# GNN chain on one core: a bound on the adjacency scatters, their pacing wait on the move ahead, and two steps of the first pass in another order

## The chip, the cores and the metric

One core of one Trainium2 chip runs the whole chain in one launch. The metric is device microseconds of that core, the median of several executions. Besides, one execution was profiled; its rows are shown below.

## What is computed

Four graph layers run one behind another on 12,500 nodes of 32 features and 200,000 edges (`src`, and `dst` in ascending order), each followed by a residual add and a layer norm:

```python
x = _layernorm(x + _L0_gnn_ref(x, edge_index, edge_weight1, edge_attr_3, edge_attr_5, W))
x = _layernorm(x + _L1_gnn_ref(src, dst, x, ...))   # 2 Chebyshev steps, then attention
x = _layernorm(x + _L2_gnn_ref(x, src, dst, edge_attr_3, edge_attr_10, edge_weight, ...))
x = _layernorm(x + _L3_gnn_ref(x, edge_index))      # segment_sum(x[src], dst)
```

Each of the two Chebyshev layers applies `segment_sum((f * dinv)[src], dst) * dinv` twice, and L3 applies `segment_sum(x[src], dst)` once. These five sums go over the same edges.

## The kernel before

**Adjacency cells.** For the five sums the kernel writes the graph once into HBM as a table `adj` of one-byte cells and multiplies with it on TensorE ("dense pass"). The edges lie as 128 partitions by T = 1568 columns. `scatter_cells` (L789 to L805) issues one indirect DMA of POOL (GpSimd) per column t, which writes 128 cells. `cells_of_edges` (L1056, on DVE, VectorE) makes the cell index and the worth of each edge; an edge that repeats an earlier pair is sent to a cell of its own in a SPARE region behind the CELLS that the passes read. 28 groups of 56 columns (GRP) make the chunks; `chunk_landed` (L779) waits until a chunk has landed and raises `scattered`. In the chunks of `PACED` (0 to 5 and 20 to 27, L92) scatter n waits until scatter n−2 has landed (L797); that wait stands directly ahead of the DMA and belongs to it.

The 1568 scatters lie in three places on POOL's queue: t = 0 to 335 (HEAD) at the end of `l0_pass` (L996), behind the 1568 gathers of L0; t = 336 to 359 in the norm stage behind it (L1330); t = 360 to 1567 in the first dense pass, cheb0a.

**Beside HEAD.** In `l0_pass` PE (TensorE) counts the degrees of the nodes: 112 groups, each of one-hots by DVE (`one_hots`, L1051, two buffers, "lo" and "hi") and 14 matmuls with 14 weight loads (`degrees`, L1217). They come behind the last chunk of L0's own arithmetic. DVE waits for a buffer until the group that used it is counted. The block of `l0_pass` (L932) ends when all engines are done.

**A dense pass** (`dense_pass`, L589) sums over 126 chunks of 128 cell columns in 11 rounds of 12 (the last of 6). The first 28 chunks are the overflow blocks: rows for edges of nodes that have many. Round OV_R = 2 holds the last of them (chunks 24 to 27) and first node chunks; rounds 3 to 10 are nodes alone. SP (SyncE) loads a round in 14 slices into a ring of four slots (`cell_load`, L579); PE runs 84 matmuls per slice (L657) and raises `cells_used`; DVE adds up the parts (L724).

In the first pass the rounds go in the order `AS_READY`: before the change [0, 3, 4, 5, 6, 7, 1, 8, 9, 2, 10]. Ahead of each round SP waits until `scattered` shows that the chunks which that round needs are in (L622).

Once OV_R is done: DVE evicts it (L724), ACT (ScalarE) writes the block sums `over` to HBM (L672) and reads them back turned (L674), DVE adds them to the excess sums, scans them (L751 to L755) and raises `over_summed`. POOL then scatters the 56 columns of `ov_rows` (L700, "burst" below), ACT loads them back (L676), PE makes seven crossing sums (`cross`, L637), in this pass behind the last round, and DVE adds all and finishes the nodes (L734, L1392). The next pass starts from its result.

The excess sums need 56 bounded indirect gathers of POOL (L691), of rows that the overflow blocks didn't take. In the first pass they lie between t = 1119 and t = 1120. In the other passes gathers and burst are throttled, two per slice that PE has used (L690, L699).

Of the kernel before, what the change touches and what calls it, by code (L numbers as in the profile page):

```python
# [21 lines left out]
I32 = mybir.dt.int32  # L22
U8 = mybir.dt.uint8
F8 = mybir.dt.float8e3
ALU = mybir.AluOpType
# [3 lines left out]
P = 128  # L29
# [9 lines left out]
HL, HR = 2 * GRP, GRP  # L39
# [25 lines left out]
def gnn_kernel(nc, x, src, dst, emb_t, attr3, attr5, edge_w, edge_w1, l0_w, lam, cheb_w, cheb_b,  # L65
               gat_ws, gat_bs, gat_wd, gat_bd, gat_attn, w1, w2, out):
    NJ = x.shape[1]
    T = src.shape[1]
    ROWS = P * NJ
    EP = P * T  # L70
# [9 lines left out]
    CHUNKS = BT + NJ  # L80
    ROUNDS = [list(range(c, min(c + RC, CHUNKS))) for c in range(0, CHUNKS, RC)]
    CELLS = CHUNKS * P * ROWS
    SPARE = -(-CELLS // 2 ** 18) * 2 ** 18
    assert EP <= 2 ** 18
    LAST_W = len(ROUNDS[-1])
    LAST_C = ROUNDS[-1][0]
    assert NJ % RUN == 0 and all((c * 171) >> 11 == c // RC for c in range(CHUNKS))
# [3 lines left out]
    HEAD, NEXT, PAUSE = 6 * GRP, 6 * GRP + 24, (BT - 8) * GRP  # L91
# [7 lines left out]
    with top:  # L99
        def keep(name, shape, dt=F32):  # L100
            return top.enter_context(nc.sbuf_tensor(name, shape, dt))
# [3 lines left out]
        def signal(name):  # L105
            sem = top.enter_context(nc.semaphore(name))
            level[id(sem)] = 0
            return sem

        def at(sem, count):  # L110
            return level[id(sem)] + count
# [11 lines left out]
        start_rows = nc.dram_tensor("start_rows", [EP, D], F32).ap()  # L123
        hidden = nc.dram_tensor("hidden", [P, T, 16], F32).ap()
        unit = nc.dram_tensor("unit", [P, T // C_MSG, 3, C_MSG], F32).ap()
        adj = nc.dram_tensor("adj", [SPARE + EP, 1], U8).ap()
        adj_flat = adj.rearrange("n a -> (n a)")
        ov_rows = nc.dram_tensor("ov_rows", [ROWS, D], F32).ap()
        over_rows = nc.dram_tensor("over_rows", [P * BT, D], F32).ap()
# [26 lines left out]
        sq = keep("sq", [P, NJ, D])  # L156
# [13 lines left out]

        key = spread[:, 0:TX].bitcast(I32)
        own_cell = sq[:].rearrange("p j f -> p (j f)")[:, 0:T].bitcast(I32)
        spare = sq[:].rearrange("p j f -> p (j f)")[:, T:2 * T].bitcast(I32)
        repeat = agg[:, 0:T // 2].bitcast(BF16)
        later = agg[:, T // 2:T].bitcast(BF16)
        equal = agg[:, T:T + (T + GRP) // 2].bitcast(BF16)
# [12 lines left out]
        keys_made = signal("keys_made")  # L189
# [375 lines left out]
        N_R = len(ROUNDS)  # L565
        SLICES = NJ // RUN
        PASS_LOADS = N_R * SLICES
        OV_R = (BT - 1) // RC
        PLAIN = list(range(N_R))
        by_node = PLAIN[OV_R + 1:N_R - 1]  # L570
        AS_READY = [0, *by_node[:5], *range(1, OV_R), *by_node[5:], OV_R, N_R - 1]
        assert sorted(AS_READY) == PLAIN
        N_DYN = len(by_node)
        DYN0 = RC * (OV_R + 2) - 1 - BT
# [14 lines left out]
        def dense_pass(tag, number, table_sb, back, cells, finish, more=False, normed=None, scatters=None):  # L589

            LOAD0 = number * PASS_LOADS
            OV_END = BT - OV_R * RC
            ORDER = AS_READY if scatters else PLAIN
            BACK = N_R if scatters else OV_R + 4
# [4 lines left out]
            with ExitStack() as st:  # L599
# [12 lines left out]
                with nc.Block() as block:  # L612
# [68 lines left out]
                    @block.gpsimd  # L681
                    def _(pool):
                        if scatters:
                            cell, worth = scatters
                            scatter_cells(pool, cell, worth, NEXT, PAUSE)
                        pool.wait_ge(rows_out, at(rows_out, 16))
                        pool.wait_ge(sums_blank, at(sums_blank, 1))
                        for t in range(NS):
                            if t and t % 2 == 0 and not scatters:
                                pool.wait_ge(cells_used, LOAD0 + t // 2)  # L690
                            pool.indirect_dma_start(out=sums[:, t, :], out_offset=None, in_=dense_rows,  # L691
                                                    in_offset=bass.IndirectOffsetOnAxis(ap=extra_i[:, t:t + 1], axis=0),
                                                    bounds_check=ROWS - 1, oob_is_err=False).then_inc(extra_in, 16)
                        if scatters:
                            scatter_cells(pool, cell, worth, PAUSE, T)
                        pool.wait_ge(over_summed, at(over_summed, 1))
                        for t in range(NS):
                            if t and t % 2 == 0 and not scatters:
                                pool.wait_ge(cells_used, LOAD0 + (OV_R + 1) * SLICES + t // 2)  # L699
                            pool.indirect_dma_start(out=ov_rows, out_offset=bass.IndirectOffsetOnAxis(ap=orow_i[:, t:t + 1], axis=0),  # L700
                                                    in_=sums[:, t, :], in_offset=None, bounds_check=ROWS - 1,
                                                    oob_is_err=False).then_inc(over_out, 16)
# [86 lines left out]
        def scatter_cells(pool, cell, worth, first, last):  # L789

            for t in range(first, last):
                c = t // GRP
                if c in PACED:
                    n = PACED.index(c) * GRP + t % GRP
                    done = paced_out[n % 2]
                    if n >= 2:
                        pool.wait_ge(done, 16 * (n // 2))  # L797
                else:
                    done = adj_out[UNPACED.index(c) % 2]
                pool.indirect_dma_start(out=adj, out_offset=bass.IndirectOffsetOnAxis(ap=cell[:, t:t + 1], axis=0),  # L800
                                        in_=worth[:, t:t + 1].bitcast(U8), in_offset=None).then_inc(done, 16)
                if c and t % GRP == (2 if c in PACED and c - 1 in PACED else GRP - 1):
                    chunk_landed(pool, c - 1)
            if last == T:
                chunk_landed(pool, BT - 1)  # L805

        def l0_pass(lo_f, hi_f, cell, worth):
# [11 lines left out]
            with ExitStack() as st:  # L819
# [66 lines left out]
                n = T // CH // 2  # L886
                n_chunks = T // CH
                FILL = CELLS // P // n_chunks
                REP = 12
                assert FILL * P * n_chunks == CELLS and FILL % REP == 0 and FILL // REP <= CH * D * 4  # L890
                blank = zeros[:].bitcast(U8)[:, 0:FILL // REP].rearrange("p (a n) -> p a n", a=1).to_broadcast([P, REP, FILL // REP])
                adj_fill = adj_flat[0:CELLS].rearrange("(p c a n) -> p c a n", p=P, c=n_chunks, a=REP)
                assert GRP == 2 * n_chunks
                wcol = stat[:].rearrange("p j f -> p (j f)")[:, 0:24]
                flat_rows = rows[1][:].rearrange("p t f -> p (t f)")
# [36 lines left out]
                with nc.Block() as block:  # L932
# [48 lines left out]
                    @block.gpsimd  # L981
                    def _(pool):
                        nc.gpsimd.memset(wd[:], 0.0)
                        nc.gpsimd.memset(zeros[:], 0.0).then_inc(s_pool, 1)
                        nc.gpsimd.memset(zero_b[:], 0.0)
                        nc.gpsimd.iota(spare, [[1, T]], base=0, channel_multiplier=T)
                        nc.gpsimd.affine_select(out=lower[:], in_=ones[:], compare_op=ALU.is_ge, fill=0.0,
                                                base=0, pattern=[[1, P]], channel_multiplier=-1).then_inc(s_pool, 1)
                        for c in range(n_chunks):
                            b = c % 2  # L990
                            pool.wait_ge(loaded[b], at(loaded[b], 64 * (c // 2 + 1)))
                            for t in range(CH):
                                row_gather(pool, rows[b][:, t, :], table_l0, idx[b][:, t:t + 1]).then_inc(gathered[b], 16)
                        pool.wait_ge(adj_zero, 16 * n_chunks)
                        pool.wait_ge(cells_turned, 32)
                        scatter_cells(pool, cell, worth, 0, HEAD)  # L996

                    @block.vector
                    def _(v):
                        V = nc.vector  # L1000
# [55 lines left out]
                        def cells_of_edges(link):  # L1056

                            link(V.tensor_scalar(equal[:, 0:T], repeat, float(CAP - 1), 1.0, ALU.min, ALU.add))
                            link(V.tensor_scalar(own_worth[:], equal[:, 0:T], 0.25, None, ALU.mult, saturate=False))
                            own = key[:, HL:HL + T]  # L1060
                            link(V.tensor_scalar(own_cell, later, 1.0, -1.0, ALU.min, ALU.mult))
                            link(V.tensor_scalar(own, own, 2, None, ALU.logical_shift_left))
                            link(V.tensor_scalar(own, own, 2, None, ALU.logical_shift_right))
                            link(V.tensor_scalar(spare, spare, SPARE, None, ALU.bitwise_or))
                            link(V.tensor_tensor(spare, spare, own, ALU.bitwise_xor))
                            link(V.tensor_tensor(spare, spare, own_cell, ALU.bitwise_and))
                            V.tensor_tensor(own_cell, spare, own, ALU.bitwise_xor).then_inc(keys_made, 1)

                        def one_chunk(c, b, times, first=False, last=False):
                            link, count = chain(v, s_v, start + c * LINKS)  # L1070
# [40 lines left out]
                        link, count = chain(v, s_v, start + before)  # L1111
# [1387 lines left out]
        with ExitStack() as edges:  # L2499
            cell = edges.enter_context(nc.sbuf_tensor("cell", [P, T], I32))  # L2500
            worth = edges.enter_context(nc.sbuf_tensor("worth", [P, T], F8))
# [6 lines left out]
            with ExitStack() as st:  # L2508
# [6 lines left out]
                for r, x0 in enumerate((x_cur, h)):  # L2515
                    dense_pass(f"cheb{r}a", 2 * r, sq, back, cells, step_finish(x0, x1, back), more=True,
                               scatters=None if r else (cell, worth))
# [55 lines left out]
```

## Time and profile before

| what | us |
|---|---|
| median of 3 runs (lowest, highest) | 13905.08 (13892.36, 14013.36) |
| the profiled execution, run | 14046.1 |
| the profiled execution, span | 14044.4 |
| busy in it: POOL | 7935.3 |
| busy in it: PE matmul, PE weight load | 5640.9, 5052.7 |
| busy in it: DVE | 5165.7 |
| busy in it: ACT | 2179.9 |

Engines are named PE (matmul), PEld (PE's weight load), DVE, ACT, POOL and SP; a trailing q (POOLq, ACTq, SPq) is an engine's sequencer, which issues DMAs, moves and waits. All times in rows are microseconds from the span's start unless marked ns. L800 is line 800 of the kernel before.

### The profile page before, as it was taken

The numbers are of one execution on the slowest core, as the hardware profiler recorded it, in microseconds if no ns is written. First come the engines' busy times: TensorE is split into PE (matmuls) and PEld (weight loads), VectorE is DVE, ScalarE is ACT, GpSimd is POOL, SyncE is SP. The second block draws the span as 40 slices with busy tenths as digits, with TensorE's granted clock in tenths as the row PEclk, the third lists the DMA queues.
The fourth block names the chain that finished last, engine by engine and source line by source line (L and its number), as shares of the span: only waits on it lengthen the run. The fifth ranks groups of instructions, "written<-read, shape, count | busy, mean of one in ns | idle before, by whom it ended". The sixth has DMA issues, their size and how long they took to land. (4 is left out here: it accounts for less than half of the span.)

```text
span 14044.4 us, 188013 instructions
## 1 busy us (share of the span) xinstructions
PE 5640.9 (40%) x81726; PEld 5052.7 (36%) x81726; DVE 5165.7 (37%) x5510; ACT 2179.9 (16%) x3067; POOL 7935.3 (57%) x7343
## 2 busy tenths in 40 slices
PE   1000000030000059688889200000006999996669
PEld 0000000020000059688888100000005788885568
DVE  4554543191000000201011122222315999996711
ACT  0111110000000000000000111111113555553300
POOL 5777777607777720311120577777676777775130
PEclk5555555555555579898999555555557999998889
DMA  4554542000000059687888111111111111111169
GB/s 167 168 182 163 181 162 88 0 2 9 16 4 8 4 194 350 251 318 277 323 309 322 30 40 34 39 34 39 29 25 21 40 40 40 40 40 31 34 248 337
DMA packets 533467, 1628.65 MB, mean 116 GB/s; under 512 B 249113, under 2 KB 331537, under 8 KB 441169
## 3 DMA queue, kind: packets, MB, share of 16 engines
q1 hardware_dynamic: 260992, 1373.93, 26.6%
q0 software_dynamic: 234368, 154.18, 6.2%
q10 hardware_dynamic: 37328, 88.94, 1.7%
q8 instruction: 639, 10.47, 0.3%
q14 instruction: 140, 1.14, 0.0%
HBM read 1265.79 MB, written 355.70 MB: 115 GB/s over the span
## 5 line engine op out<-in xcount | busy, mean ns | idle before, releaser
L223 POOL DMA_INDIRECT z_l<-table,idx_l x1568 | 1917.6, 1223 | 596.6 <-issue 489.9
L223 POOL DMA_INDIRECT g_l<-table_l,idx_l x1568 | 1661.5, 1060 | 523.0 <-issue 514.9
L800 POOL DMA_INDIRECT adj<-worth,cell x1568 | 1651.6, 1053 | 521.3 <-issue 496.5
L223 POOL DMA_INDIRECT g_gat<-table,idx_gat x1568 | 1620.4, 1033 | 562.6 <-issue 544.9
L2125 PE MATMUL p_t<-prod,ident 128*128 128x192 f32 x9464 | 1761.2, 336 | 162.2 <-ACT agg L2187 81.8
L2125 PEld LDWEIGHTS p_t<-prod,ident 128*128 128x128 f32 x9464 | 1546.4, 193 | 234.0 <-issue 173.1
L657 PE MATMUL acc_cheb0a<-parts_cheb0a,cells_cheb 128*128 128x96 bf16 x12348 | 629.9, 208 | 1765.1 <-issue 1760.1
L657 PEld LDWEIGHTS acc_cheb0a<-parts_cheb0a,cells_cheb 128*128 128x128 fp8e3 x12348 | 561.6, 99 | 1834.6 <-issue 1828.6
L1213 PE MATMUL p_h<-wd,emb_s 80*128 80x128 f32 x392 | 104.2, 444 | 2028.0 <-DMA emb_s<-in_emb_t 926.4
L1787 PE MATMUL pr<-diag,ones 128*128 128x256 f32 x2 | 1.2, 714 | 2231.8 <-DVE diag L1805 2231.8
L2394 DVE TENSOR_TENSOR prod<-p_t,h_l 128x768 f32<-128x768 f32 x784 | 744.3, 949 | 330.4 <-remote 181.8
L1213 PEld LDWEIGHTS p_h<-wd,emb_s 80*128 80x128 f32 x392 | 87.8, 327 | 2044.2 <-issue 1806.3
L1787 PEld LDWEIGHTS pr<-diag,ones 128*128 128x128 f32 x2 | 0.5, 310 | 2232.1 <-DVE diag L1805 2232.1
L539 ACT ACTIVATE xt_mix<-pt_mix 128x384 f32<-128x384 f32 (+3 forms) x75 | 31.5, 420 | 4587.3 <-PE pt_mix L516 4493.9
L2397 DVE TENSOR_TENSOR prod<-p_t,xv 128x768 f32<-128x768 f32 x784 | 742.8, 947 | 0.0
L724 DVE TENSOR_REDUCE over_cheb0a<-acc_cheb0a 128x384 f32<-128x1152 f32 (+1 forms) x3 | 3.3, 1091 | 1883.9 <-PE acc_cheb0a L657 1883.9
L223 POOL DMA_INDIRECT agg<-scanned_rows,end_i x196 | 200.2, 1021 | 801.8 <-POOLq L932 393.0
L657 PE MATMUL acc_l<-parts_l,cells_l 128*128 128x96 bf16 x12348 | 553.5, 207 | 123.1 <-issue 73.8
L657 PEld LDWEIGHTS acc_l<-parts_l,cells_l 128*128 128x128 fp8e3 x12348 | 537.5, 98 | 143.1 <-issue 137.9
L657 PE MATMUL acc_cheb0b<-parts_cheb0b,cells_cheb 128*128 128x96 bf16 x12348 | 551.7, 207 | 82.6 <-issue 65.8
L657 PE MATMUL acc_cheb1b<-parts_cheb1b,cells_cheb 128*128 128x96 bf16 x12348 | 555.6, 207 | 70.8 <-issue 56.6
L657 PE MATMUL acc_cheb1a<-parts_cheb1a,cells_cheb 128*128 128x96 bf16 x12348 | 549.9, 207 | 70.5 <-issue 56.6
(474 smaller groups left out, 11339.2 us busy)
## 6 DMA issues: line engine op xcount, KB each, us to landing
cells_cheb<-adj SPq DMA_DIRECT2D x560, 1344.0 KB
adj<-zeros SPq DMA_DIRECT2D x28, 7056.0 KB
cells_l<-adj SPq DMA_DIRECT2D x140, 1344.0 KB
cells_cheb<-adj SPq DMA_DIRECT2D x56, 672.0 KB
gat_rows<-prod_gat ACTq DMA_DIRECT2D x28, 952.0 KB
g_l<-table_l,idx_l POOLq DMA_INDIRECT x1568
start_rows<-zeros SPq DMA_DIRECT2D x28, 896.0 KB
scanned_rows<-msg_l ACTq DMA_DIRECT2D x28, 896.0 KB
```

The lines of the kernel that those rows point to most:

```text
L223: return pool.indirect_dma_start(out=dest, out_offset=None, in_=table_ap, in_offset=bass.IndirectOffsetOnAxis(ap=index, axis=0))
L539: nc.scalar.activation(xt[g % 2][0:nj * D, 0:n_srcs * P], pt[g % 2][0:nj * D, 0:n_srcs * P], ACT.Copy).then_inc(s_xt, 1)
L657: last = nc.tensor.matmul(acc[t % 2][:, c // HELD, h * 3 * D:(h + 1) * 3 * D], cells[n % SLOTS][:, (i * m + c) * P:(i * m + c + 1) * P], m ...
L724: last = V.tensor_reduce(dest[:, first:first + k * m, :].rearrange("p (b c) f -> p b (c f)", c=m), acc[i % 2][:, b:b + k, 0:m * 3 * D].rea ...
L800: pool.indirect_dma_start(out=adj, out_offset=bass.IndirectOffsetOnAxis(ap=cell[:, t:t + 1], axis=0), in_=worth[:, t:t + 1].bitcast(U8), i ...
L1213: last = nc.tensor.matmul(p_h[:, g * P:(g + 1) * P], emb_s[b][:, (g0 + g) * P:(g0 + g + 1) * P], wd[:], start=True, stop=True)
L1787: nc.tensor.matmul(pr[:].rearrange("p a q -> p (a q)"), ones[:], diag[:].rearrange("p a q -> p (a q)"), start=True, stop=True).then_inc(s_ ...
L2125: last = nc.tensor.matmul(p_sum6, ident[:], prod[prod_buffer(b, q)][:, :, k, :], start=(k == 0), stop=(k == kept - 1))
L2394: V.tensor_tensor(into[:, :, :, 0:24], scalar_pair(k).rearrange("p t (k f) -> p t k f", k=16), h_b, ALU.mult)
L2397: V.tensor_tensor(into.rearrange("p t u (i w) -> p (t u) i w", w=M)[:, :, 3:6, :], w_uw, x_ui, ALU.mult).then_inc(t_used, 1)
```

## The change

Scatters: `adj` shrinks to CELLS. A repeat now gets bit 28 set in its index, which lies out of bounds, and each scatter carries `bounds_check=CELLS - 1, oob_is_err=False`, so that its cell is not written. A DMA with a bound is preceded on POOL's queue by a MOVE of the bound into a register, and the pacing wait, which stands ahead, now sits on that MOVE. `cells_of_edges` takes six DVE operations instead of nine; the iota that filled `spare` goes.

First pass: the scatters from t = 360 to the last run in one go, and the 56 excess gathers come behind them. `AS_READY` becomes [0, 3, 4, 5, 6, 7, 1, 8, 2, 9, 10]: OV_R goes ahead of the last but one node round.

```diff
-        adj = nc.dram_tensor("adj", [SPARE + EP, 1], U8).ap()
+        adj = nc.dram_tensor("adj", [CELLS, 1], U8).ap()
...
-        AS_READY = [0, *by_node[:5], *range(1, OV_R), *by_node[5:], OV_R, N_R - 1]
+        AS_READY = [0, *by_node[:5], *range(1, OV_R), *by_node[5:-1], OV_R, by_node[-1], N_R - 1]
...
-                            scatter_cells(pool, cell, worth, NEXT, PAUSE)
+                            scatter_cells(pool, cell, worth, NEXT, T)
                         pool.wait_ge(rows_out, at(rows_out, 16))
                         pool.wait_ge(sums_blank, at(sums_blank, 1))
                         for t in range(NS):
...
-                        if scatters:
-                            scatter_cells(pool, cell, worth, PAUSE, T)
                         pool.wait_ge(over_summed, at(over_summed, 1))
...
                 pool.indirect_dma_start(out=adj, out_offset=bass.IndirectOffsetOnAxis(ap=cell[:, t:t + 1], axis=0),
-                                        in_=worth[:, t:t + 1].bitcast(U8), in_offset=None).then_inc(done, 16)
+                                        in_=worth[:, t:t + 1].bitcast(U8), in_offset=None, bounds_check=CELLS - 1,
+                                        oob_is_err=False).then_inc(done, 16)
...
-                        nc.gpsimd.iota(spare, [[1, T]], base=0, channel_multiplier=T)
...
-                            own = key[:, HL:HL + T]
-                            link(V.tensor_scalar(own_cell, later, 1.0, -1.0, ALU.min, ALU.mult))
-                            link(V.tensor_scalar(own, own, 2, None, ALU.logical_shift_left))
-                            link(V.tensor_scalar(own, own, 2, None, ALU.logical_shift_right))
-                            link(V.tensor_scalar(spare, spare, SPARE, None, ALU.bitwise_or))
-                            link(V.tensor_tensor(spare, spare, own, ALU.bitwise_xor))
-                            link(V.tensor_tensor(spare, spare, own_cell, ALU.bitwise_and))
-                            V.tensor_tensor(own_cell, spare, own, ALU.bitwise_xor).then_inc(keys_made, 1)
+                            link(V.tensor_scalar(own_cell, later, 1.0, float(2 ** 28), ALU.min, ALU.mult))
+                            link(V.tensor_tensor(own_cell, own_cell, key[:, HL:HL + T], ALU.bitwise_or))
+                            link(V.tensor_scalar(own_cell, own_cell, 2, None, ALU.logical_shift_left))
+                            V.tensor_scalar(own_cell, own_cell, 2, None, ALU.logical_shift_right).then_inc(keys_made, 1)
```

## Rows read from the trace of the kernel before

**Rows 1.** Groups by line and form, POOL: names, count | busy us, mean ns | idle before, releasers

```profile
L800 POOL DMA_INDIRECT adj<-worth,cell x1568 | 1651.6, 1053 | 521.3 <-issue 496.5 <-DMA adj<-worth,cell 15.0 <-POOLq L1324 9.8
...
L986 POOL IOTA sq<- 128x1568 int32 x1 | 1.4, 1432 | 0.0
```

**Rows 2.** One line's instructions, L800 and L1051: ns min/median/max, first to last start

```profile
L800 POOL DMA_INDIRECT adj<-worth,cell x1568: 967/1096/2892, 2279.7 to 5051.9; - x196
...
L1051 DVE TENSOR_TENSOR lo<-p_sv,lo_f x112: 2010/2010/2026, 2313.7 to 3102.8; 128x1792 bf16<-128x1792 f32 x112
```

**Rows 3.** Windows: from:to, length, busy (x instructions) by engine, PE clock, DMA share, GB/s

```profile
2280.00:2742.00 462.00, 17.22 (x182) 14.43 (x182) 75.34 (x49) 5.17 (x2) 352.02 (x335) 0.50 0.04 5
2770.00:3109.00 339.00, 130.01 (x1373) 108.90 (x1373) 338.36 (x198) 0.00 (x0) 0.00 (x0) 0.50 0.00 1
4338.00:4426.00 88.00, 7.65 (x32) 3.23 (x31) 0.00 (x0) 0.00 (x0) 68.51 (x63) 0.50 0.02 0
4426.00:5053.00 627.00, 53.54 (x224) 23.47 (x224) 0.00 (x0) 0.00 (x0) 472.52 (x449) 0.50 0.04 7
5053.00:5081.00 28.00, 3.85 (x23) 2.08 (x24) 0.00 (x0) 0.00 (x0) 0.00 (x0) 0.50 0.00 0
5081.00:5630.00 549.00, 515.24 (x11839) 509.22 (x11836) 24.25 (x46) 0.00 (x0) 1.26 (x1) 0.99 0.95 354
```

**Rows 4.** Timeline of DVE in HEAD: start, duration, engine, line, operation, [idle before]

```profile
2408.64 2.02 DVE L1051 TENSOR_TENSOR lo<-p_sv,lo_f 128x1792 bf16<-128x1792 f32 x1 [35.68 <-issue]
2410.58 1.58 DVE L1051 TENSOR_TENSOR hi<-p_sv,hi_f 128x1372 bf16<-128x1372 f32 x1
```

**Rows 5.** Timeline of the first pass, the end of its scatters

```profile
5041.07 0.24 PE L657 MATMUL acc_cheb0a<-parts_cheb0a,cells_cheb 128*128 128x96 bf16 x1 [2.56 <-issue]
...
5042.47 0.10 PEld L657 LDWEIGHTS acc_cheb0a<-parts_cheb0a,cells_cheb 128*128 128x128 fp8e3 x1 [2.69 <-issue]
...
5051.85 1.10 POOL L800 DMA_INDIRECT adj<-worth,cell  x1 [0.30 <-issue]
```

**Rows 6.** Windows of the second pass, cheb0b: a burst, and throttled gathers (last row)

```profile
5965.00:5970.00 5.00, 4.39 (x104) 4.25 (x102) 4.97 (x11) 0.00 (x0) 2.53 (x1) 1.00 0.94 380
...
5990.00:6010.00 20.00, 3.56 (x16) 1.44 (x15) 0.00 (x0) 0.00 (x0) 15.13 (x16) 0.50 0.07 19
...
6020.00:6050.00 30.00, 27.55 (x614) 26.39 (x612) 0.00 (x0) 0.00 (x0) 14.24 (x15) 1.00 0.94 338
```

**Rows 7.** Timeline of POOL: its first work behind HEAD

```profile
3136.20 4.24 POOL L223 DMA_INDIRECT agg<-scanned_rows,end_i  x1 [393.00 <-POOLq L932]
```

**Rows 8.** One line's instructions, L700, 5620 to 5636: ns min/median/max, first to last start

```profile
L700 POOLq MOVE  x11: 29/29/29, 5628.0 to 5635.9; - x11
L700 POOL DMA_INDIRECT ov_rows<-sums_cheb0a,orow_i x4: 983/989/3541, 5628.7 to 5635.2; - x4
```

**Rows 9.** One line's instructions, L787: the wait for the last scatter's landing

```profile
L787 POOLq EVENT_SEMAPHORE  x1: 1389/1389/1389, 5052.7 to 5052.7; - x1
```

**Rows 10.** Timeline of POOL: early HEAD scatters

```profile
2282.27 0.97 POOL L800 DMA_INDIRECT adj<-worth,cell  x1 [0.30 <-issue]
...
2287.37 0.97 POOL L800 DMA_INDIRECT adj<-worth,cell  x1 [0.31 <-issue]
```

**Rows 11.** Timeline of the first pass, its end

```profile
5545.26 1.36 DVE L724 TENSOR_REDUCE agg<-acc_cheb0a 128x384 f32<-128x1152 f32 x1 [51.35 <-PE acc_cheb0a L657]
5599.94 0.56 DVE L724 TENSOR_REDUCE over_cheb0a<-acc_cheb0a 128x128 f32<-128x384 f32 x1 [53.32 <-PE acc_cheb0a L657]
...
5628.74 3.54 POOL L700 DMA_INDIRECT ov_rows<-sums_cheb0a,orow_i  x1 [575.79 <-DVE sums_cheb0a L755]
...
5711.24 0.62 DVE L734 TENSOR_TENSOR back<-back,crossed_cheb0a 128x448 f32<-128x448 f32 x1 [79.10 <-DMA back<-ov_rows]
```

**Rows 12.** DMA issues, cheb0b: engine, operation, count, KB, median us to landing

```profile
over_rows<-over_cheb0b ACTq DMA_DIRECT2D x1, 448.0 KB, 34.1
```

**Rows 13.** Timeline of DVE in L0, behind the cell indices

```profile
2280.94 1.55 DVE L1023 TENSOR_TENSOR term<-g_l,p_sv 128x1344 f32<-128x1344 f32 x1 [29.90 <-DMA g_l<-table_l,idx_l]
```

More of the change, by code:

```diff
@@ L82, in gnn_kernel @@
     CELLS = CHUNKS * P * ROWS
-    SPARE = -(-CELLS // 2 ** 18) * 2 ** 18
-    assert EP <= 2 ** 18
     LAST_W = len(ROUNDS[-1])
@@ L172, in gnn_kernel @@
         own_cell = sq[:].rearrange("p j f -> p (j f)")[:, 0:T].bitcast(I32)
-        spare = sq[:].rearrange("p j f -> p (j f)")[:, T:2 * T].bitcast(I32)
         repeat = agg[:, 0:T // 2].bitcast(BF16)
@@ L891, in l0_pass @@
                 blank = zeros[:].bitcast(U8)[:, 0:FILL // REP].rearrange("p (a n) -> p a n", a=1).to_broadcast([P, REP, FILL // REP])
-                adj_fill = adj_flat[0:CELLS].rearrange("(p c a n) -> p c a n", p=P, c=n_chunks, a=REP)
+                adj_fill = adj_flat.rearrange("(p c a n) -> p c a n", p=P, c=n_chunks, a=REP)
                 assert GRP == 2 * n_chunks
```

## The prediction

> **What bounds the kernel now.** I read the page's slices first: PE is idle in most of them, and where it is idle POOL issues indirect DMAs. The groups by line say which: 1568 scatters of L800 are on POOL between 2279.7 and 5051.9, 1.096 us each at the median [rows 2], and 496.5 us of "issue" gaps lie ahead of them [rows 1], 0.30 us for most: one starts every 1.40 us. The pacing waits on them, which sit on the DMA itself, cost only 15.0 us in all [rows 1]: as they stand they hold back nothing.
>
> The stretches show what the scatters do to others. In the HEAD stretch (t < 336) POOL issues 335 DMAs in 462 us, 1.38 us each, and PE runs 182 matmuls, 13 groups of 14 of the degree count; right behind, with POOL silent, it runs 1373 matmuls, 98 groups, in 339 us: 3.46 us a group [rows 3]. In between, DVE's next one-hot waits 35.68 us, which with its own 2.0 and 1.6 us is one group per 39.2 us, or 1.40 us for each of its 14 weight loads and 14 matmuls [rows 2, 4]. The same shows in the pass: PE alternates a matmul and a weight load, each 1.40 us behind the other (2.56 and 2.69 us idle on its two rows), while POOL keeps that beat [rows 5]. In the last 627 us of scattering the pass gets 224 matmuls done; in the 549 us after it 11,839 [rows 3]. So while POOL issues back to back at 1.40 us, PE gets one instruction per POOL DMA. I call it the freeze. It is a matter of rate: in the second pass a burst of scatters brings PE from 104 matmuls in 5 us to 16 in 20 us, yet with one gather per 2 us (15 in 30 us) PE does 614 matmuls and 612 loads in the same 30 us [rows 6].
>
> So the freeze costs twice: in HEAD it pushes 339 us of degrees behind the scatters (POOL's next work starts at 3136.20, after 393.00 us of waiting for the block's end [rows 7]), and in the first pass it pushes nearly all matmuls behind them. There POOL's own work, not PE's, sets when the 549 us begin.
>
> **The change, part by part.** *Bound and hold.* A bounded indirect DMA is preceded by a MOVE on POOL's queue (29 ns at L700), and the DMA starts 0.7 us after it: 5628.0 to 5628.7 [rows 8]. The MOVE itself costs nothing where POOL is saturated: the 56 bounded gathers of L691 and 7 unbounded scatters around them take 88 us, 1.40 us each as all others [rows 3]. What counts is that the pacing wait now sits on the MOVE, so the DMA behind it isn't yet in POOL's queue when the landing is seen. A landing: the last scatter starts at 5051.85, the wait for it begins at 5052.7 and lasts 1.389 us, to 5054.1, 2.2 us after the start [rows 5, 9]. With two in flight, scatter n starts 2.2 + 0.7 us after n−2 did: one per 1.45 us. Bounds: without any cost of the hold 1.275 us, the cadence of the first free scatters (2282.27 to 2287.37 in four steps [rows 10]); at the upper end 1.50 us, if landings grow by a tenth. I take 1.445 us, since two rows make it up. That is just above the 1.40 us at which the freeze holds, and the rest is left to PE. How much PE gets in it: in [rows 6] 15 gathers of 1.40 us leave 9 us of the 30 for 1226 instructions, at most 7.3 ns each.
>
> The Trainium skill, "Perfetto Trace Analysis", section "DMA Instruction — SWDGE (GPSIMD)", says that a DMA's wait sits in a wait queue while the sequencer goes on to the next instruction; the 15.0 us of pacing waits agree, and by this rule a wait moved onto the MOVE holds the sequencer where it did not before.
>
> *HEAD.* Degrees begin at 2313.7 [rows 2] and the scatters now end at 2279.7 + 336 × 1.445 = 2765 instead of 2742: +23 us. Each scatter leaves 0.045 us, so a group of 28 PE instructions (28 × 7.3 = 0.20 us) takes 4.6 scatters, 6.6 us: 68 groups by 2765, the other 44 at 3.46 us until 2917 instead of 3109: −192 us. With 1.47 us a scatter it is 0.07 us, 4.3 us a group: 102 groups by 2774, the rest until 2809: −300. Since 7.3 ns is a ceiling (PE ran unhindered there), I take −250. The far ends are 0 (cadence stays at or under 1.40) and −340 (all degrees lie under the scatters, 2769).
>
> *Paced scatters of the pass* (448, t ≥ 1120). POOL takes 448 × 0.045 = 20 us longer. But here 760 unpaced scatters come first, and PE's arrears show: after the last scatter PE still crawls for 28 us, 23 matmuls [rows 3]. 20 us of slack pays down most of that, and PE gains hardly a round ahead: +20 − 20 = 0. Ends: +31 (1.47, nothing paid), and −70: no arrears, 31 us of slack / 7.3 ns = 4250 instructions = 2125 matmuls, 99 us at 549 us per 11,839, less 31.
>
> *Gathers moved behind the scatters.* The 56 gathers and their 7 neighbours hold 88 us at 4338 with 32 matmuls of PE [rows 3]; behind the scatters they hold the same time in the same freeze. `scattered` rises 75 us earlier, but SP and PE can't use it until POOL is silent: 0. If PE were free in them, 75 us of matmuls would be gained; nothing in a 1.3 to 1.4 us cadence speaks for that.
>
> *Round of the last blocks one place earlier.* Before: evicted at 5599.94, burst of 56 scatters from 5628.74, first cross sum on DVE at 5711.24 [rows 11]; PE has nothing left in the burst. After: evicted where its neighbour was, 5545.26. The block sums now go out while the ring loads: 34.1 us as in the second pass [rows 12], with about 17 us for the way back and DVE's sums over_summed comes at 5597. The burst (56 × 1.29 = 72 us) runs to 5669, but 32 us of matmuls are still ahead of PE. [rows 6] show that a burst freezes PE after some 10 us, so some 20 us are left until the burst is done: rounds end at 5696, cross sums at 5699 instead of 5711: −12. Ends: 0 (all arrears paid after it) and −32 (no freeze, back load landed at 5679).
>
> *DVE and POOL in L0.* Three fewer DVE operations and an iota of 1.43 us [rows 1]. DVE waits 29.90 us for the last gather right after them [rows 13], which hides them; if that cover went, the change would gain more, not less. The iota lies ahead of the first gather: −1.
>
> Sum: −250 + 0 + 0 − 12 − 1 = −263 us on the profiled execution (span 14044.4, run 14046.1). That is 141 us above the median of 13905.08, for which no view gives a reason; I take the step from the median: **13642 us**.
>
> **The rivals.** *A, the hold doesn't reach the freeze.* If landings under load are seen earlier than the 2.2 us of the lone last scatter, or the MOVE's 0.7 us overlaps, the cadence is 1.40 or below and the beat is still POOL's. Speaks for it: only 0.045 us separate the two. Against: 1.389 us of waiting were seen after the last issue, so it is not early. Then only the tail and the iota remain: 13905 − 13 = 13892.
> The Trainium skill, "DMA: Bandwidth & Descriptors", section "Anatomy of one DMA — SWDGE (gpsimd) path", gives a fixed 2.0 us per such DMA; with the 0.7 us of the row that estimate is 1.35 us per scatter, under 1.40, and the sum would be that of rival A. The trace has 2.2 us, which decides.
>
> *B, the hold costs more than it frees* (slower). If each held scatter also loses the 0.30 us gap or the queue must refill, the cadence is 1.70 us: 784 × 0.30 = +235 us of POOL. In the pass it is paid in full unless PE runs ahead. It decides from 1.58 us on (784 × 0.18 = 141 us) if PE gains nothing in return. For it: POOL's span sets the pass. Against: at 2 us per gather PE ran free [rows 6], so a slow POOL gives back degrees. 13905 + 235 − 13 = 14127.
>
> *C, both stretches come free*: HEAD −340, paced scatters −70, tail −32, −1: 13462. For it: 7.3 ns is a ceiling. Against: the arrears of 28 us.
>
> **How the numbers follow.** Forecast 0.46 (its own range 13500 to 13760), A 0.36, B 0.08, C 0.10. The range reaches to C's end and past A's: 13450 to 13930; outside it lie B and a little of A and C. One per cent, 139 us, is about what a measurement of this kernel can tell from no change. Faster by more: the forecast and C, less the part of the forecast that falls short, 0.54; within: A and that part, 0.38; slower: B, 0.08.
>
> **What would show it.** In the profile after: the HEAD scatters' beat (1.43 to 1.50 and the degrees' one-hots every 4 to 8 us: right; 1.40 and 39 us: A; over 1.6: B). POOL's idle time after HEAD should fall from 393 us to about 120. The paced stretch of the pass should show few more matmuls than 224. The gathers' place should change no PE count. In the tail, the burst should begin near 5597 on the old scale, with PE frozen in its second half. I am wrong if the freeze isn't set by POOL's rate but by something that a bound alters (descriptors that are no longer written for repeats, or a bounded issue itself), or if it goes altogether.

## The result, and the profile after

The changed kernel takes 13632.34 us (median of 10 runs, 13486.04 to 13682.97); the kernel before, run beside it, 13993.36 us. The ratio is 0.9732, with a 95% interval of 0.9682 to 0.9781. The profiled execution has a span of 13597.1 us.

The time is 10 us from the forecast, and the step is not: 263 us were forecast from the 13905.08 us of three runs; ten runs of the kernel before have a median of 13993.36, 25 later runs one of 13959.47, so that the change brings 327 to 361 us.

The stages of the two profiles place it (first starts on POOL, in us of each span; a second profile of the changed kernel, run later, beside them):

| start of | before | after | after, second profile |
|---|---|---|---|
| first scatter of HEAD | 2279.7 | 2277.9 | 2277.6 |
| POOL's next work behind HEAD | 3136.2 | 2910.1 | 2910.4 |
| scatter t = 360 (first pass) | 3306.5 | 3081.3 | 3081.2 |
| scatter t = 1120 | 4426.5 | 4140.0 | 4141.8 |
| last scatter | 5051.9 | 5062.7 | 5060.8 |
| burst of `ov_rows` | 5628.7 | 5250.3 | 5227.8 |
| next pass's first gather | 5744.5 | 5384.2 | 5382.1 |
| span | 14044.4 | 13597.1 | 13662.9 |

HEAD gives 226 us, the first pass another 134: 360 us by the start of the next pass, within 2 us in the second profile. What is left of the 447 us between the spans lies behind it, in code that the change doesn't touch. That rest takes 8299.9 us before, and 8144 to 8410 in the profiles below, with no relation to the edits; I count the 360. One of these profiles, that of hold_all, is of an execution slower than its other runs (13916.1 us beside 13699.34 to 13876.36).

The groups by line of the changed kernel, POOL (columns as in [rows 1]; L795 is the scatter):

```profile
L795 POOL DMA_INDIRECT adj<-worth,cell x1568 | 1541.7, 983 | 996.2 <-issue 667.3 <-DMA adj<-worth,cell 319.1 <-POOLq L1315 9.9
```

The pacing waits now cost 319.1 us instead of 15.0, but nearly all of it falls in the pass, beside PE's loads. In HEAD the hold shows mainly in longer gaps between two DMAs (POOL's waits from 2270 to 2860, us in total, times, longest; the kernel before, then the changed one):

```profile
POOL adj L800 <- issue: 107.6, 334, 2.7
POOL adj L800 <- DMA adj<-worth,cell: 2.8, 2, 2.0
```
```profile
POOL adj L795 <- issue: 165.6, 323, 4.3
POOL adj L795 <- DMA adj<-worth,cell: 19.0, 13, 2.5
```

From its first start to its last, HEAD's 336 scatters take 513.0 us (2277.9 to 2790.9) instead of 462.4 (2279.7 to 2742.1): 1.53 us each instead of 1.38. POOL's idle time behind HEAD answers to [rows 7] (timeline):

```profile
2910.12 4.24 POOL L220 DMA_INDIRECT agg<-scanned_rows,end_i  x1 [118.24 <-POOLq L928]
```

393.00 us have become 118.24. The degrees in between, DVE's one-hots in HEAD (timeline; [rows 4]):

```profile
2407.14 2.02 DVE L1046 TENSOR_TENSOR lo<-p_sv,lo_f 128x1792 bf16<-128x1792 f32 x1 [35.68 <-remote]
...
2484.16 2.02 DVE L1046 TENSOR_TENSOR lo<-p_sv,lo_f 128x1792 bf16<-128x1792 f32 x1 [34.30 <-remote]
...
2519.33 2.02 DVE L1046 TENSOR_TENSOR lo<-p_sv,lo_f 128x1792 bf16<-128x1792 f32 x1 [3.56 <-remote]
...
2551.38 2.01 DVE L1046 TENSOR_TENSOR lo<-p_sv,lo_f 128x1792 bf16<-128x1792 f32 x1
```

For 200 us of held scatters nothing changes: 39 us a group as before. Then, within 50 us, the wait is gone, and DVE runs without a gap though POOL still scatters. The paced part of the first pass does the same (windows as in [rows 3], with PE, PEld, DVE, ACT and POOL in this order; followed by the tail):

```profile
4140.00:4216.00 76.00, 6.67 (x28) 2.78 (x27) 0.00 (x0) 0.00 (x0) 50.00 (x51) 0.50 0.02 0
4216.00:4500.00 284.00, 241.60 (x5359) 233.09 (x5360) 5.43 (x4) 0.00 (x0) 84.41 (x87) 0.94 0.85 311
4500.00:4640.00 140.00, 12.14 (x260) 11.15 (x256) 1.36 (x1) 0.00 (x0) 88.31 (x90) 0.56 0.06 15
...
5066.00:5140.00 74.00, 15.40 (x122) 10.12 (x123) 0.00 (x0) 0.00 (x0) 55.35 (x56) 0.52 0.26 93
5140.00:5250.00 110.00, 100.90 (x2256) 99.21 (x2257) 10.46 (x37) 0.00 (x0) 0.28 (x1) 0.95 0.86 317
5250.00:5326.00 76.00, 17.85 (x220) 11.80 (x217) 4.26 (x2) 0.00 (x0) 57.60 (x56) 0.57 0.20 57
5326.00:5350.00 24.00, 18.30 (x348) 17.52 (x348) 0.08 (x1) 0.00 (x0) 0.00 (x0) 0.78 0.88 302
```

76 us of the old beat with 28 matmuls, then 5359 matmuls in 284 us at a granted clock of 0.94 (0.50 where PE is frozen), while POOL falls to 87 scatters, 3.26 us each. From 4500 on PE has caught up and waits for chunks (SP waits 134.3 us of these 140 for the next one), and POOL is back at 1.56 us a scatter. The last three rows are the tail: free rounds, then the burst with 220 matmuls in 76 us, then the rest of the rounds. POOL's timeline shows the held beat with PE frozen and with PE running:

```profile
4214.72 0.98 POOL L795 DMA_INDIRECT adj<-worth,cell  x1 [0.65 <-issue]
4216.02 0.98 POOL L795 DMA_INDIRECT adj<-worth,cell  x1 [0.32 <-issue]
4217.65 0.98 POOL L795 DMA_INDIRECT adj<-worth,cell  x1 [0.66 <-issue]
...
4476.02 0.98 POOL L795 DMA_INDIRECT adj<-worth,cell  x1 [4.65 <-DMA adj<-worth,cell]
4477.43 0.98 POOL L795 DMA_INDIRECT adj<-worth,cell  x1 [0.43 <-issue]
4484.21 0.98 POOL L795 DMA_INDIRECT adj<-worth,cell  x1 [5.79 <-DMA adj<-worth,cell]
```

Two scatters take 2.93 us, 1.465 each, in the first; 8.2 us in the second, where the landing is late beside the ring's loads.

### The profile page after: what moved, and what is told of

The parts are those of the page before. It is cut to its first block and busy times, and to the rows that moved or that the text cites. A ratio compares the mean times of both kernels' runs of the same rounds, so it can differ in the third digit from the quotient of the medians.

```text
span 13597.1 us, 189577 instructions
## 1 busy us (share of the span) xinstructions
PE 5626.3 (41%) x81726; PEld 5057.5 (37%) x81726; DVE 5161.8 (38%) x5507; ACT 2179.7 (16%) x3067; POOL 7820.2 (58%) x7342
## 5 line engine op out<-in xcount | busy, mean ns | idle before, releaser
L795 POOL DMA_INDIRECT adj<-worth,cell x1568 | 1541.7, 983 | 996.2 <-issue 667.3
L654 PEld LDWEIGHTS acc_cheb1b<-parts_cheb1b,cells_cheb 128*128 128x128 fp8e3 x12348 | 537.4, 98 | 90.0 <-issue 85.4
```

Source lines behind the costliest of these rows:

```text
L654: last = nc.tensor.matmul(acc[t % 2][:, c // HELD, h * 3 * D:(h + 1) * 3 * D], cells[n % SLOTS][:, (i * m + c) * P:(i * m + c + 1) * P], m ...
```

## The experiments

Theories, before the runs. **Hold**: the wait on the sequencer keeps POOL above 1.40 us per DMA, and that alone frees PE. **Bound**: the bounded form, or the repeats that are no longer written, frees it. **Order**: the two moves shorten the pass. Each run was timed beside the kernel before, whose median was 13903.69 to 14073.64 us from one group of runs to the next, so ratios are compared, and stages of the profiles (first starts on POOL, us of the span). The last column counts PE's matmuls from scatter t = 1120 to the last one:

| kernel | ratio, 95% interval | behind HEAD | last scatter | next pass | matmuls beside t ≥ 1120 |
|---|---|---|---|---|---|
| before | 1 | 3136.2 | 5051.9 | 5744.5 | 223 |
| changed | 0.9732 (0.9682 to 0.9781) | 2910.1 | 5062.7 | 5384.2 | 9169 |
| order_only | 0.9988 (0.9957 to 1.0019) | 3136.0 | 4974.3 | 5736.7 | 224 |
| hold_only | 1.0019 (0.9983 to 1.0056) | 3135.5 | 5051.2 | 5745.2 | 223 |
| no_pacing | 0.9985 (0.9954 to 1.0016) | 3135.7 | 4990.3 | 5726.4 | 226 |
| bound_only | 0.9756 (0.9691 to 0.9820) | 2932.9 | 5164.1 | 5428.3 | 9141 |
| hold_sem | 0.9786 (0.9715 to 0.9858) | 2880.9 | 5092.9 | 5356.6 | 9142 |
| hold_head | 0.9865 (0.9793 to 0.9938) | 2912.6 | 4763.6 | 5512.2 | 227 |
| hold_all | 0.9825 (0.9730 to 0.9920) | 2935.8 | 5182.2 | 5504.1 | 4704 |
| tail_held | 0.9771 (0.9694 to 0.9849) | 2930.3 | 5080.9 | 5387.5 | 9169 |
| depth3 | 0.9987 (0.9950 to 1.0025) | 3136.6 | 4991.5 | 5733.5 | 225 |
| drain_head | 0.9692 (0.9637 to 0.9746) | 2838.0 | 4986.2 | 5308.8 | 9169 |
| changed, again | 0.9760 (0.9719 to 0.9801) | 2910.4 | 5060.8 | 5382.1 | 9169 |
| var_depth | 0.9668 (0.9639 to 0.9697) | 2830.1 | 4972.0 | 5293.9 | 9161 |

### The moves alone: order_only

```diff
+        AS_READY = [0, *by_node[:5], *range(1, OV_R), *by_node[5:-1], OV_R, by_node[-1], N_R - 1]
+                            scatter_cells(pool, cell, worth, NEXT, T)
-                            scatter_cells(pool, cell, worth, PAUSE, T)
```

> The two moves of the first pass alone (gathers behind the scatters, OV_R one place earlier), scatters as before. Hold theory (the pacing wait on the move lets PE go): nothing in HEAD, next POOL work behind it again near 3136, the paced scatters again at 1.40 us with under 300 matmuls of PE; the pass ends some 12 us earlier, total 0 to -30 us against the kernel before. Order theory (the moves made the first pass shorter): the pass ends some 130 us earlier, total -130.

HEAD is unchanged, and the pass ends 8 us earlier. Its tail (timeline; [rows 11]):

```profile
5576.91 3.55 POOL L698 DMA_INDIRECT ov_rows<-sums_cheb0a,orow_i  x1 [523.50 <-DVE sums_cheb0a L753]
```
```profile
5702.29 1.74 PE L640 MATMUL crossed_cheb0a<-spread,ocross_lo 128*128 128x448 f32 x4
```
```profile
5703.48 0.62 DVE L732 TENSOR_TENSOR back<-back,crossed_cheb0a 128x448 f32<-128x448 f32 x1 [0.17 <-DVE agg L722]
```

The burst comes 52 us earlier than 5628.74, yet DVE adds the first crossing sum at 5703.48 instead of 5711.24: in the burst PE gets 206 matmuls done in 75 us, and its rounds end at 5702, behind the burst. The order theory falls.

### Bound and hold without the moves: bound_only

The changed kernel with `AS_READY` and the gathers' place of before.

> Bound, cell indices and held scatters alone, gathers and rounds in the order of before. Hold theory: HEAD -226 us and PE released some 80 us into the paced scatters, total -330 to -370 us against the kernel before, within 30 us of the changed kernel. Order theory: HEAD -226 alone, total about -230.

Most of the gain is there: the next pass begins 316 us earlier than before, 44 later than in the changed kernel. Of these 44, 23 lie in HEAD, where the two kernels don't differ (the five profiles with this HEAD and the second one of the changed kernel go on between 2910.1 and 2935.8), and 21 behind t = 360: 2324.4 us to the next pass (3103.9 to 5428.3) against 2302.9.

### A hold without the bound: hold_only and hold_sem

```diff
                         pool.wait_ge(done, 16 * (n // 2))
+                        pool.reg_mov(held_reg, 1)     # hold_only
+                        pool.sem_inc(held, 1)         # hold_sem
```

> The kernel before with one move of a constant into a POOL register behind each pacing wait, so that the wait sits on the move; no bound, cells and orders as before. Hold theory: same as bound_only, 1.45 us per held scatter, HEAD -226, total -330 to -370. Bound theory (the bounded DMA form, or repeats that are no longer written, frees PE): as the kernel before, 1.40 us per scatter, 0 us.

> The kernel before with an increment of an unused semaphore behind each pacing wait, an instruction of POOL's sequencer that carries the wait; no bound, cells and orders as before. Hold theory: held scatters at 1.45 to 1.5 us, next POOL work behind HEAD some 226 us earlier, PE released in the paced scatters of the pass, total -300 to -370 against the kernel before, as bound_only. Theory that the hold needs the bounded form too: 1.40 us per scatter, degrees one group per 39 us, total 0.

hold_only tells nothing of the hold: nobody reads the register, its profile holds no move ahead of the scatters, and its waits cost 17.7 us, as before. It is a repeat of the kernel before and shows how far that repeats: 5745.2 against 5744.5 at the next pass. hold_sem has the increments (groups by line, then windows in HEAD and in the pass):

```profile
L802 POOL DMA_INDIRECT adj<-worth,cell x1568 | 1585.5, 1011 | 938.7 <-issue 606.1 <-DMA adj<-worth,cell 322.8 <-POOLq L1326 9.8
```
```profile
2400.00:2500.00 100.00, 6.63 (x70) 5.55 (x70) 20.32 (x12) 0.00 (x0) 63.34 (x66) 0.50 0.02 0
2500.00:2700.00 200.00, 76.85 (x812) 64.36 (x812) 199.19 (x117) 0.00 (x0) 124.65 (x130) 0.50 0.02 1
...
4172.00:4440.00 268.00, 22.95 (x96) 9.94 (x95) 0.00 (x0) 0.00 (x0) 171.40 (x177) 0.50 0.03 5
4440.00:4800.00 360.00, 308.19 (x6820) 297.42 (x6821) 8.15 (x6) 0.00 (x0) 110.54 (x114) 0.93 0.84 312
```

One scatter per 1.55 us in HEAD (2284.3 to 2802.9), PE free in both stretches, the next pass at 5356.6: the hold alone does it, with no bound and no move. The bound costs little: the scatters t = 360 to 1119, unpaced, take 1040.2 us here (first start 3051.9, last 4092.1), 1056.4 in bound_only (3103.9 to 4160.3) and 1045.5 in no_pacing (3306.4 to 4351.9), so 0.007 to 0.021 us more for each bounded one.

The Trainium skill, "Perfetto Trace Analysis", section "DMA Instruction — SWDGE (GPSIMD)", puts a DMA's own wait into a wait queue behind which the sequencer goes on; the two runs agree: with the same wait HEAD's scatters start every 1.38 us where it stands ahead of the DMA (hold_only, 2278.9 to 2741.4) and every 1.55 us where it stands on an instruction of the sequencer (hold_sem).

### Bound without a hold: no_pacing

```diff
-    PACED = [*range(HEAD // GRP), *range(PAUSE // GRP, BT)]
+    PACED = []
```

> The changed kernel with no pacing at all (PACED empty, all chunks counted as the unpaced ones): bound and both moves stay, nothing is held. Hold theory: PE gets one instruction per scatter throughout, degrees run behind HEAD, time as the kernel before or up to 30 us less. Bound theory: as the changed kernel, -360.

PE is frozen throughout; POOL issues one bounded scatter per 1.39 us in HEAD. The bound theory falls.

### The rate: depth3

The changed kernel with three paced scatters in flight; the wait sits on the move as there.

```diff
-                    if n >= 2:
-                        pool.wait_ge(done, 16 * (n // 2))
+                    if n >= 3:
+                        pool.wait_ge(done, 16 * (n // 3))
```

> The changed kernel with three paced scatters in flight instead of two; the wait still sits on the move. Rate theory (PE is free only while POOL issues slower than one per 1.40 us): three in flight allow one scatter per (2.2 + 0.7) / 3 = 0.97 us, so POOL is back at 1.28 to 1.40 us; degrees one group per 39 us, PE frozen to the last scatter, times of no_pacing: 0 to -30 us against the kernel before. Theory that any stop of POOL's sequencer frees PE: as the changed kernel, -330 to -370.

Windows in HEAD and in the paced part:

```profile
2340.00:2740.00 400.00, 13.24 (x140) 11.10 (x140) 35.18 (x20) 0.00 (x0) 308.52 (x288) 0.50 0.02 0
4130.00:4700.00 570.00, 51.14 (x216) 21.94 (x215) 0.00 (x0) 0.00 (x0) 411.95 (x418) 0.50 0.03 5
```

288 scatters in 400 us, 1.39 us each, and 10 groups of degrees; PE is as frozen as before. The sequencer is held here too: in HEAD a move runs 1.8 us ahead of the start of its DMA (median), against 9.5 us in no_pacing and 0.8 us in the changed kernel. So holding the sequencer is not enough by itself; what counts is what it leaves on POOL: at 1.40 us per scatter and less PE stays frozen, at the held 1.53 us it comes free, though not at once. The rate and the number in flight change together here. That the rate is what matters is argued; var_depth below speaks for it (three in flight at 2.2 us, PE free). In no run here is POOL slower by other means than a wait of its sequencer.

### Each stretch for itself: hold_head

```diff
-    PACED = [*range(HEAD // GRP), *range(PAUSE // GRP, BT)]
+    PACED = [*range(HEAD // GRP)]
```

> The changed kernel with only chunks 0 to 5 paced; the last eight chunks of the pass are bounded and unpaced. If the two stretches add up: HEAD -226 us, the pass as with the moves alone (PE frozen to the last scatter, -10 to -20 us), total -235 to -250 against the kernel before and some 110 to 120 us above the changed kernel. If the pass gained from something else than its held scatters: within 30 us of the changed kernel.

HEAD keeps its gain (2912.6), and the paced part is back at 227 matmuls. From t = 360 to the next pass it takes 2428.3 us (3083.9 to 5512.2), the changed kernel 2302.9: the held last eight chunks are worth 125 us.

The groups by line of this kernel hold a warning:

```profile
L795 POOL DMA_INDIRECT adj<-worth,cell x1568 | 1543.5, 984 | 694.4 <-issue 667.2 <-DMA adj<-worth,cell 17.4 <-POOLq L1315 9.9
```

Its waits on landings come to 17.4 us, hardly more than the 15.0 of the kernel before, though HEAD is held and PE comes free in it. The sum of these waits doesn't tell whether a hold works; the time from start to start does (1.54 us in HEAD, 2282.7 to 2797.6).

### More of it: hold_all and tail_held

```diff
+    PACED = list(range(BT))                                                        # hold_all
+                                pool.wait_ge(paced_out[t % 2], PACED_ALL + 16 * (t // 2))   # tail_held, gathers; the burst likewise
```

> The changed kernel with all 28 chunks paced and held. Rate theory (a held POOL leaves PE its instructions wherever rounds are ready): PE runs rounds from about 100 us into the pass instead of 650, the scatters t 360 to 1119 take 1.46 us (+55 us) plus what PE's ring loads cost them, and that cost (297 us in the paced stretch of the changed kernel) moves forward with the rounds: total -20 to +60 against the changed kernel. If release needs the few in flight of the last chunks alone: PE stays frozen until t 1120, +55.

> The changed kernel with the 56 excess gathers and the 56 scatters of ov_rows of the first pass held two in flight too. Rate theory: PE is no longer frozen in either burst, OV_R is done some 50 us sooner after the last scatter, PE's rounds end before the burst, first cross sum 30 us earlier, total -30 against the changed kernel. Rival: beside PE's ring loads each held pair takes 6 to 8 us as in the paced stretch, the gathers need 100 us and more, over_summed comes later: 0 to +60.

hold_all frees PE early, as the rate theory says: PE's first matmuls of the pass come at 3588.5, and as many lie ahead of t = 1120 as beside the scatters behind it (windows):

```profile
3560.00:4382.00 822.00, 223.58 (x4704) 215.31 (x4704) 5.43 (x4) 0.00 (x0) 452.44 (x462) 0.63 0.26 95
4382.00:5182.00 800.00, 213.47 (x4704) 208.22 (x4704) 5.43 (x4) 0.00 (x0) 438.59 (x447) 0.64 0.27 97
```

But the last scatter comes no earlier, since POOL pays 1.78 us a scatter from 3560 on, and the expected cost was too small: from t = 360 to the next pass it takes 2392.3 us (3111.8 to 5504.1), 89 more than the changed kernel. Its ratio overlaps with that of the changed kernel; that it is slower as a whole is not settled.

tail_held has PE free beside the gathers, and much of the time went to them: 105.3 us of waiting on POOL (groups by line) for the 56. The burst comes at 5263.4, but this profile was already 20 us behind at t = 360; from there to the next pass it takes 2285.8 us (3101.7 to 5387.5), 15 to 17 less than the two profiles of the changed kernel (2302.9 and 2300.9). That is half of the 30 expected, since the gathers grew as the rival said; the ratio doesn't tell the two kernels apart.

```profile
L695 POOL DMA_INDIRECT sums_cheb0a<-dense_rows,extra_i x56 | 55.9, 998 | 114.7 <-DMA sums_cheb0a<-dense_rows,extra_i 105.3 <-issue 7.3 <-DMA adj<-worth,cell 2.1
```

### The arrears: drain_head and var_depth

Why does PE stay frozen for 200 us under a hold that later frees it? If POOL's earlier DMAs are still ahead of it, a short slow stretch at the start should end that.

```diff
                         pool.wait_ge(done, 16 * (n // 2))
+                    if 1 <= n < 18:
+                        pool.wait_ge(paced_out[(n - 1) % 2], 16 * ((n - 1) // 2 + 1))
```

> The changed kernel with only one in flight for the first 18 scatters of HEAD (2.9 us each, some 25 us more of POOL). Arrears theory (PE stays slow for 200 us after the hold begins since POOL's earlier DMAs are still ahead of it, and the hold's slack works them off): PE is free by 2340 instead of 2500, the degrees are done some 130 us earlier, POOL's next work behind HEAD at about 2845 instead of 2905, total -60 against the changed kernel. If the delay has another cause: degrees free near 2500 or later again, total +25.

Windows at the start of HEAD:

```profile
2280.00:2340.00 60.00, 9.28 (x98) 7.78 (x98) 56.96 (x39) 5.17 (x2) 17.67 (x18) 0.50 0.16 36
2340.00:2400.00 60.00, 23.87 (x252) 19.99 (x252) 60.00 (x36) 0.00 (x0) 37.62 (x39) 0.50 0.02 1
```

PE is free from 2340 on, 18 groups in 60 us, and stays so at the held beat of two (39 scatters in 60 us). POOL goes on at 2838.0 instead of 2910.1, and the pass ends 75 us earlier, nearly all of it by HEAD's 72. So at the same held beat PE can be frozen for 200 us or be free from the start, and what came before decides between them. That earlier DMAs are still ahead of PE is a name for this; no view shows them.

A second profile of the changed kernel went with the next run:

> The changed kernel unaltered, a second profile of it on the chip of the next run. HEAD's release some 100 to 250 us into the held scatters, next POOL work near 2905, the first pass's end within 40 us of the first profile's by stage; total -330 to -360 against the kernel before.

It agrees: DVE's waits in HEAD end near 2512 us, POOL goes on at 2910.4, and the next pass begins 2 us earlier than in the first profile. The burst begins 23 us earlier, but PE's rounds end only 2 us earlier (5347.6 against 5349.7).

var_depth puts one in flight for the first 18 of both paced stretches, three for the next 100 of the pass and two elsewhere:

```diff
+                    k = n if n < HEAD else n - HEAD
+                    d = 1 if k < 18 else 3 if n >= HEAD and k < 118 else 2
+                    if n >= d:
+                        pool.wait_ge(paced_out[(n - d) % 4], 16 * ((n - d) // 4 + 1))
```

> The changed kernel with the number in flight chosen by place: one for the first 18 scatters of HEAD and of the paced part of the pass (to work off arrears), three for the next 100 of the pass, two for all others. Rate theory with PE's ring loads as the brake: while PE loads at full speed a landing takes some 7 us, so three in flight give one scatter per 2.4 us instead of 3.6 and PE stays free; the paced part takes 40 to 60 us less, HEAD 60 to 75 less: total -100 to -130 against the changed kernel. If three in flight freeze PE even then: HEAD's -60 to -75 alone, the pass 0 to +60.

Windows of the pass:

```profile
4080.00:4160.00 80.00, 76.92 (x1734) 76.09 (x1735) 1.36 (x1) 0.00 (x0) 15.70 (x16) 0.97 0.94 349
4160.00:4300.00 140.00, 120.03 (x2605) 112.91 (x2602) 2.71 (x2) 0.00 (x0) 61.37 (x63) 0.97 0.82 296
```

Three in flight beside the ring's loads give 63 scatters in 140 us, 2.2 us each, and PE stays free, as expected. But the 18 single ones ahead of them, with PE free from 4080 on, take 5 us each (16 in 80 us), which eats it up: from t = 1120 to the last scatter 916.7 us against 922.7. HEAD's gain remains. With 0.9668 (0.9639 to 0.9697) beside 0.9760 (0.9719 to 0.9801) in the same group of runs it is the fastest kernel here; against the changed kernel's median it is 13454.9 to 13604.24 us.

## Why the prediction was right and wrong

**What bounds the kernel**: right at the saturated beat, with one PE instruction per POOL DMA at 1.40 us (depth3), and only in part above it. There the forecast had PE take up the slack of HEAD at once; measured, PE stays frozen at the held beat for 76 us and more behind a saturated stretch (hold_sem: 268), and is free from the start behind a slow one (drain_head). The 15.0 us of waits were read as the sign that nothing was held back. Nothing was, but the sign is a poor one: hold_head has 17.4.

**Bound and hold**: the beat was forecast at 1.445 us. A steady pair gives 1.465, the mean over HEAD is 1.53, above the stated 1.50. The hold is what acts (hold_sem), not the bound (no_pacing). That the bound costs nothing was off by 0.007 to 0.021 us a scatter, 5 to 16 us over the 760 unpaced ones.
The Trainium skill, "DMA: Bandwidth & Descriptors", section "Anatomy of one DMA — SWDGE (gpsimd) path", led with its fixed 2.0 us to an estimate of 1.35 us and to rival A; the measured 1.465 us of a steady pair decides for the 2.2 us of the trace.

**HEAD**: −250 forecast, −226 measured, right in size, and POOL's wait of 118.24 us is the forecast 120. The difference is in the scatters, whose last one starts 49 us later than before where +23 was said. The way there was not as I had it. I spread PE's share evenly, a group per 6.6 us; measured are 39 us a group for 200 us, and then groups every 3.4 us, at DVE's own pace. The ceiling of 7.3 ns per instruction played no part. (In the forecast's case of 1.47 us, 4.3 us a group give 107 groups by 2774, not 102.)

**Paced scatters of the pass**: wrong, and the largest miss. The step read "20 us of slack pays down most of that, and PE gains hardly a round ahead: +20 − 20 = 0". Measured: the arrears are gone after 76 us, 51 scatters, in the changed kernel (268 us in hold_sem), not after 448. From then on PE isn't confined to the slack: beside its ring loads POOL falls to 3.26 us a scatter, and PE gets its whole rate. POOL pays 922.7 us for the stretch instead of 625.4, +297; PE does 9169 matmuls in it instead of 223, which at 549 us per 11,839 is 415 us. The difference, −118, is what hold_head takes away again (125). Rival C had this stretch at −70 and was nearer, for the wrong reason as well.

**Gathers behind the scatters, round moved**: −12 forecast, −8 alone (order_only), −21 beside the hold (bound_only against the changed kernel). The burst freezing the last rounds came as forecast: 220 matmuls in 76 us, and rounds that end 24 us behind it where 20 were said (the 5696 of the forecast doesn't follow from its terms: 5669 and 20 make 5689).

**DVE and iota**: −1 forecast, −1.8 measured at the first scatter, which is inside the spread of the profiles here (2275.8 to 2284.4).

**The sum**: −263 forecast, −360 by stages. That the forecast time met the measured one is luck: the 13905.08 us it was taken from lies 54 to 88 us under the median of more runs, which hides most of what the sum left out.

Open is why the arrears in the pass last some 50 us in bound_only, 76 in the changed kernel and 268 in hold_sem at nearly the same beat, and what holds them; no run looks into it.

## What to carry to other kernels

Where POOL issues indirect DMAs back to back, look at what the other engines get done in the same windows: if they advance one instruction per POOL DMA, POOL's rate is the price, and a tenth of a microsecond above the saturated beat can be worth hundreds. Here a pacing wait only paced where it stopped the sequencer: see in the timeline whether the time from one DMA's start to the next has grown. And when a hold begins behind a saturated stretch, try to begin it slower; 18 single scatters at the start of HEAD were worth 75 us more by stages.

## What the runs showed of the hardware that was not expected

The freeze has a memory: at the same held beat of about 1.5 us PE was frozen for 200 us behind a saturated stretch, and free from the start behind 18 scatters at 3.3 us. Beside ring loads of 311 GB/s a hold of two in flight falls to 3.26 us per scatter by itself. One of three in flight, at which PE stayed frozen throughout in depth3 (1.39 us), left it free at 2.2 us in var_depth, where PE was free and loading when it began.
